# First attention with the batch outside: one weight split, values for four head pairs at once, one output projection a batch, layer norm within the loop

## The edit

The batch is now the outer loop and the head pair the inner one. All weights are split once, ahead of the steps. A batch of x is loaded two batches ahead, turned on TensorE within the steps and split by ScalarE and VectorE. Values are projected as three products of parts for 128 positions and four head pairs (512 columns) at once, one such tile a step. The weighed values of all eight pairs are kept in zT, and the output projection runs once a batch, in the second step of the next batch, summing the pairs in the bank. VectorE then adds 2x, and the batch's layer norm is spread over the steps that follow, its Newton steps on GpSimd; SyncE stores the result to resid and work. The steps are run in rounds of 16 (two batches). Within a step the order on TensorE, VectorE and ScalarE is new: scores 0 and 1 come one behind the other, and so do scores 2 and 3.

```diff
-    xT = sb("xT", [P, NB * SEQ])
-    w_all = sb("w_all", [P, 3, HEADS * DK])
...
-    w_parts = sb("w_parts", [P, 2, 2, 2 * P], F32R)
+    w_parts = sb("w_parts", [P, 2, 3, HEADS * DK], F32R)
...
+    w_in = probsT[:, :, :, :, :].rearrange("p u h t q -> p (u h t q)")[:, 0:3 * HEADS * DK].rearrange("p (i c) -> p i c", i=3)
+    zT = sb("zT", [P, PAIRS, SEQ])
+    x_sum = sb("x_sum", [P, SEQ])
...
+        def store_norm(b):
+            wait_apart(sp, tiles_normed, b + 1, passed_sp)
+            for store in (resid, work):
+                sp.dma_start(batch_tiles(store, b), x_sum[:, :]).then_inc(ln_done, 16)
...
+        def project(n, s, which):
+            u, pair = (s >> 3) & 1, s & 7
+            if which == 1:
+                pe.wait_ge(qk_split, 2 * n + 1)
+            elif not isinstance(n, int):
+                pe.wait_ge(v_taken, n + 3)
+            elif n > 0:
+                pe.wait_ge(v_taken, 2 if n == 1 else min(n + 3, STEPS))
+            multiply_parts(lambda a: w_parts[:, a, which, pair * P:(pair + 1) * P], lambda b: x_parts[:, u, b, :])\
+                .then_inc(qk_ready, 1)
...
+        def multiply_v(half, t):
+            at = (half & 1) * SEQ
+            multiply_parts(lambda a: x_parts[:, (half >> 1) & 1, a, t * P:(t + 1) * P], lambda b: w_parts[:, b, 2, at:at + SEQ])\
+                .then_inc(v_ready, 1)
...
-        def project_out(n):
-            pe.wait_ge(z_taken, n + 1)
+        def project_out(b):
+            if not beyond_first(b):
+                pe.wait_ge(wo_loaded, 16)
+            pe.wait_ge(z_taken, PAIRS * b + PAIRS)
             for t in range(TILES):
-                last = nc.tensor.matmul(bank[:, HEADS_OUT, t * P:(t + 1) * P], zT[:, t * P:(t + 1) * P],
-                                        wo_all[:, n >> 4, :] if isinstance(n, int) else
-                                        wo_all[:, bass.ds((n >> 4) & (PAIRS - 1), 1), :].rearrange("p c d -> p (c d)"),
-                                        start=True, stop=True)
+                for pair in range(PAIRS):
+                    last = nc.tensor.matmul(bank[:, HEADS_OUT, t * P:(t + 1) * P], zT[:, pair, t * P:(t + 1) * P],
+                                            wo_all[:, pair, :], start=(pair == 0), stop=(pair == PAIRS - 1))
             last.then_inc(y_ready, 1)
...
+        def step(i, s, past, more):
+            n = ROUND * i + s
+            scores(n, s, 0)
+            scores(n, s, 1)
+            if past:
+                if s & 7 == 1 and past > 1:
+                    project_out(2 * i + (s >> 3) - 1)
+                turn_probs(n - 1, 2)
+                if more >= 3:
+                    project_v(i, s, more)
+                turn_probs(n - 1, 3)
+            else:
+                first_v(0)
+                first_v(1)
+            if more:
+                project(n + 1, s + 1, 0)
+            if past:
+                weigh_v(n - 1, s - 1, 0)
+            scores(n, s, 2)
+            scores(n, s, 3)
+            turn_probs(n, 0)
+            if more:
+                project(n + 1, s + 1, 1)
+            turn_probs(n, 1)
+            if not past:
+                first_v(2)
+                first_v(3)
+            if s & 7 == 1 and more > 8:
+                turn_x(i, (s >> 3) + 1)
+            if past:
+                weigh_v(n - 1, s - 1, 1)
...
+        def add_y(b):
+            dve.wait_ge(y_ready, b + 1)
+            if not beyond_first(b):
+                dve.wait_ge(work_loaded, 16 * (NB // X_LOAD))
             else:
-                dve.wait_ge(y_taken, n)
-            acc = resid[:, bass.ds((n & (NB - 1)) * TILES, TILES), :].rearrange("p t d -> p (t d)")
...
+            nc.vector.scalar_tensor_tensor(x_sum[:, :], batch_tiles(work, b), 2.0, bank[:, HEADS_OUT, :],
+                                           ALU.mult, ALU.add).then_inc(y_taken, 1)
...
+        def step(i, s, past, more):
+            n = ROUND * i + s
+            turns_out = s & 7 == 1 and past > 1
+            row_max(n, 0)
+            if turns_out:
+                row_max(n, 1)
+                reciprocal(n, 0)
+                reciprocal(n, 1)
+                add_y(2 * i + (s >> 3) - 1)
+            if past:
+                take_ptA(n - 1, s - 1, 2)
+            if not turns_out:
+                row_max(n, 1)
+                reciprocal(n, 0)
+            if past:
+                take_ptA(n - 1, s - 1, 3)
+            if turns_out:
+                if more:
+                    split_low(n + 1, s + 1, 0)
+            else:
+                if more:
+                    split_low(n + 1, s + 1, 0)
+                reciprocal(n, 1)
+            row_max(n, 2)
+            take_ptA(n, s, 0)
+            row_max(n, 3)
+            take_ptA(n, s, 1)
+            reciprocal(n, 2)
+            if more:
+                split_low(n + 1, s + 1, 1)
+            if s & 7 == 1 and more > 8:
+                split_x(i, (s >> 3) + 1)
+            reciprocal(n, 3)
+            if past:
+                take_z(n - 1, s - 1)
+            if turns_out:
+                tile_stats(2 * i + (s >> 3) - 1)
+            if s & 7 == 2 and past > 2:
+                tile_moments(2 * i + (s >> 3) - 1)
...
+        def step(i, s, past, more):
+            n = ROUND * i + s
+            turns_out = s & 7 == 1 and past > 1
+            if not past:
+                take_v(1, 0, 0)
+            exponent(n, 0)
+            if turns_out:
+                exponent(n, 1)
+            if past:
+                take_ptB(n - 1, s - 1, 2)
+                if more >= 3:
+                    take_v(n + 4, v_half(s), v_tile(s))
+                take_ptB(n - 1, s - 1, 3)
+            else:
+                take_v(2, 0, 1)
+            if more:
+                take_high(n + 1, s + 1, 0)
+            if not turns_out:
+                exponent(n, 1)
+            exponent(n, 2)
+            take_ptB(n, s, 0)
+            if more:
+                take_high(n + 1, s + 1, 1)
+            take_ptB(n, s, 1)
+            if not past:
+                take_v(3, 0, 2)
+                take_v(4, 0, 3)
+            if s & 7 == 1 and more > 8:
+                take_x(i, (s >> 3) + 1)
+            exponent(n, 3)
...
-        def split_inputs(n, u):
-            wait_apart(pool, in_loaded[u], 16 * (n - u) + 32, passed_pool)
-            if not (isinstance(n, int) and n < 2):
...
+        def step(i, s, past, more):
+            n, b = ROUND * i + s, 2 * i + (s >> 3) - 1
+            there = past > 9
+            normalise(n, 0)
+            normalise(n, 1)
+            if there and s & 7 == 2:
+                seed(b)
+                newton(b, 0)
+            if there and s & 7 == 3:
+                newton(b, 2)
+            normalise(n, 2)
+            normalise(n, 3)
+            if there and s & 7 == 2:
+                newton(b, 1)
+            if there and s & 7 == 3:
+                norm_batch()
...
+def run_steps(engine, step):
+    for s in range(ROUND):
+        step(0, s, s, STEPS - 1 - s)
+    with engine.Fori(1, STEPS // ROUND - 1) as i:
+        for s in range(ROUND):
+            step(i, s, STEPS, STEPS)
+    for s in range(ROUND):
+        step(STEPS // ROUND - 1, s, STEPS, ROUND - 1 - s)
...
```

More of the change, by code:

```diff
@@ L24 @@
 STEPS = PAIRS * NB
+HALF = PAIRS // 2
 LAYERS = 2
@@ L102, in global_attention @@
     probsT = sb("probsT", [P, 2, 2, TILES, SEQ])
[L103 to L110, removed]
-    const_loaded = sem("const_loaded")
[L113 to L123, removed]
+    w_in = probsT[:, :, :, :, :].rearrange("p u h t q -> p (u h t q)")[:, 0:3 * HEADS * DK].rearrange("p (i c) -> p i c", i=3)
+    zT = sb("zT", [P, PAIRS, SEQ])
+    x_sum = sb("x_sum", [P, SEQ])
+    stats = sb("stats", [P, TILES, 6])
+    mv = sb("mv", [P, TILES, 2])
+    var = sb("var", [P, TILES])
+    rstd = sb("rstd", [P, TILES])
+    tmp = sb("tmp", [P, TILES])
+    const_loaded = sem("const_loaded")
+    w_loaded = [sem(f"w_loaded{i}") for i in range(3)]
+    wo_loaded = sem("wo_loaded")
+    x_loaded = [sem("x_loaded0"), sem("x_loaded1")]
+    work_loaded = sem("work_loaded")
+    w_high = sem("w_high")
+    w_split = sem("w_split")
+    xt_ready, xt_high, xt_split = sem("xt_ready"), sem("xt_high"), sem("xt_split")
+    qk_ready, qk_high, qk_split = sem("qk_ready"), sem("qk_high"), sem("qk_split")
+    v_ready, v_taken = sem("v_ready"), sem("v_taken")
     scores_ready = sem("scores_ready")
@@ L151, in _ @@
[L151 to L158, removed]
@@ L160, in _ @@
-        sp.wait_ge(w_loaded, 64)
+        load_x(0, 0)
+        for i, w in enumerate((w_q, w_k, w_v)):
+            sp.dma_start(w_in[:, i, :].rearrange("d (h k) -> d h k", k=DK), w.rearrange("h d k -> d h k")).then_inc(w_loaded[i], 16)
+        load_x(1, 1)
+        sp.dma_start(wo_all[:, :, :], w_o.rearrange("(c p) d -> p c d", p=P)).then_inc(wo_loaded, 16)
+        for i in range(NB // X_LOAD):
+            n = slice(i * X_LOAD, (i + 1) * X_LOAD)
```

(244 more changed lines are left out.)

87 lines of the change are left out of this document (38 added, 49 removed).

## The program it belongs to

```
def attn(x, w_q, w_k, w_v, w_o):           # 16 heads of 64
    q = einsum('bsd,hdk->bhsk', x, w_q)
    k = einsum('bsd,hdk->bhsk', x, w_k)
    v = einsum('bsd,hdk->bhsk', x, w_v)
    weights = softmax(einsum('bhqk,bhmk->bhqm', q, k) / sqrt(64))
    z = einsum('bhqm,bhmk->bhqk', weights, v)
    return x + reshape(z, (b, s, 1024)) @ w_o

x = layernorm(x + attn(x, ...))            # changed here
x = layernorm(x + two_local_layers(x, ...))
```

## The kernel as it stood

| what | before |
|---|---|
| time, median of 3 runs | 3760.88 us (3759.45 to 3760.99) |
| span of the profiled execution | 3759.1 us |
| TensorE (PE) busy | 3364.1 us (89%) |
| VectorE (DVE) busy | 2419.6 us (64%) |
| ScalarE (ACT) busy | 2243.3 us (60%) |
| GpSimd (POOL) busy | 2116.6 us (56%) |
| 140 to 1700 us, all in the first attention | PE busy 1560.0 of 1560 us, granted clock 1.00 |
| one exponential, 128x512 (L383) | mean 684 ns, and 203 ns for reading its sum |
| one ScalarE copy of a turned tile (L377) | mean 597 ns |
| one row maximum of two heads (L293) | mean 1220 ns |

### One profiled run, no edit

How to read it: one execution, slowest core, us unless ns; L and a number is a source line. 1 busy time by engine, 2 the same in 40 slices (tenths; PEclk the granted TensorE clock), 3 DMA queues, 4 the chain that set the end, 5 groups by cost and what they waited for, 6 DMA issues and landing times. The chain is left out here.

```text
span 3759.1 us, 81281 instructions
## 1 busy us (share of the span) xinstructions
PE 3364.1 (89%) x26048; PEld 2135.8 (57%) x26048; DVE 2419.6 (64%) x4524; ACT 2243.3 (60%) x6041; POOL 2116.6 (56%) x2856
## 2 busy tenths in 40 slices
PE   7999999999999999999964888888878888888882
PEld 4666666666666666666632555555555555555551
DVE  4666666666666666666664666666656666666755
ACT  5666666666666666666643555665555655655651
POOL 3555555555555555555523666666656666666650
PEclk9999999999999999999987999999999999999996
DMA  3010010010000100100101110111110111110101
GB/s 98 29 34 29 29 34 29 31 33 29 32 31 29 34 29 29 34 29 29 34 5 46 26 25 13 25 25 25 25 32 24 26 25 25 25 24 13 25 20 45
DMA packets 110332, 111.77 MB, mean 30 GB/s; under 512 B 15922, under 2 KB 85084, under 8 KB 108252
## 3 DMA queue, kind: packets, MB, share of 16 engines
q1 hardware_dynamic: 110300, 111.38, 10.8%
HBM read 10.69 MB, written 4.19 MB: 4 GB/s over the span
## 5 line engine op out<-in xcount | busy, mean ns | idle before, releaser
L424 POOL TENSOR_SCALAR probs<-probs,rec 128x512 f32<-128x512 f32 x1024 | 696.8, 693 | 812.1 <-DVE rec L298 812.1
L293 DVE TENSOR_REDUCE negmax<-bank 128x2 f32<-128x1024 f32 x512 | 624.6, 1220 | 559.2 <-PE bank L206 559.2
L383 ACT ACTIVATE probs<-bank,negmax 128x512 f32<-128x512 f32 x1024 | 691.9, 684 | 23.5 <-DVE negmax L293 14.6
L377 ACT ACTIVATE probsT<-bank 128x512 f32<-128x512 f32 x512 | 305.7, 597 | 482.6 <-PE bank L216 482.2
L216 PE MATMUL bank<-ident,probs 128*128 128x128 f32 x4096 | 560.4, 280 | 2.6 <-POOL probs L424 2.0
L216 PEld LDWEIGHTS bank<-ident,probs 128*128 128x128 f32 x4096 | 438.2, 141 | 192.3 <-POOL probs L424 98.0
L206 PE MATMUL bank<-kT,qT 64*128 64x512 f32 x3072 | 499.1, 428 | 0.0
L229 PE MATMUL bank<-probsT,v 128*64 128x512 f32 x2048 | 495.8, 605 | 0.9 <-DVE resid L316 0.9
L1262 POOL TENSOR_TENSOR probs<-probs,rec 128x1024 f32<-128x1024 f32 x128 | 242.8, 1897 | 326.3 <-DVE rec L1119 326.3
L206 PEld LDWEIGHTS bank<-kT,qT 64*128 64x128 f32 x3072 | 256.2, 185 | 200.1 <-issue 150.6
L989 ACT ACTIVATE probs<-bank,negmax 128x128 f32<-128x128 f32 x1024 | 359.3, 381 | 5.8 <-DVE negmax L1113 4.7
(11 more groups left out here) (110 smaller groups left out, 5972.4 us busy)
## 6 DMA issues: line engine op xcount, KB each, us to landing
x_slot<-xT SPq DMA_DIRECT2D x128, 256.0 KB, 2.3
w_slot<-w_all SPq DMA_DIRECT2D x128, 192.0 KB, 2.4
v_mix<-v SPq DMA_DIRECT2D x32, 512.0 KB, 4.5
v_mix<-v SPq DMA_DIRECT2D x32, 384.0 KB, 6.3
x_slot<-work SPq DMA_DIRECT2D x32, 256.0 KB, 5.3
probsT<-in_L_attn_x SPq DMA_DIRECT2D x8, 512.0 KB, 7.3
out<-resid SPq DMA_DIRECT2D x2, 2048.0 KB, 8.7
wqkv_l<-in_L_ffn_wqkv SPq DMA_DIRECT2D x2, 768.0 KB, 6.4
```

Source lines behind the costliest of these rows:

```text
L293: nc.vector.tensor_reduce(negmax[:, t, :], bank[:, 2 * (t % 2):2 * (t % 2) + 2, :], AX_X, ALU.max, negate=True).then_inc(max_ready, 1)
L377: nc.scalar.activation(probsT[:, u, 1, :, t * P:(t + 1) * P], bank[:, 5, :].rearrange("p (k q) -> p k q", q=P), ACT.Copy).then_inc(ptB_tak ...
L383: last = nc.scalar.activation(probs[:, t, h, :], bank[:, 2 * (t % 2) + h, :], ACT.Exp, bias=negmax[:, t, h:h + 1], accum_out=sums[:, t, h: ...
L424: nc.gpsimd.tensor_scalar(probs[:, t, h, :], probs[:, t, h, :], rec[:, t, h:h + 1], 1.0, ALU.mult, ALU.mult).then_inc(normed, 1)
```

## Expected

TensorE was taken as the limit in the first attention. Sixteen batches at +80 us, the start at -17 us and the end at -32 us gave together +31 us: 3790 us predicted, range 3710 to 3835 us.

## Measured

The edit cost 2.6% of the run time.

The changed kernel takes 3859.71 us (median of 4 runs, 3852.72 to 3860.64) against 3760.93 us for the kernel before (4 runs, 3759.45 to 3761.65). The ratio is 1.026, 95% interval 1.0245 to 1.0274. The prediction was 3790 us with a range to 3835 us: the direction was right, the loss of 99 us was over three times the 29 us forecast.

A forecast was written before the change was run, and what follows sets the result against it.

The forecast's parts named there:

- TensorE bounds the steps: First attention: TensorE is busy throughout, one step (head pair of one batch) taking 14.80 us, eight steps 118.4 us.
- two waits a step: Second-head bank: free about 4.4 us after scores(0) began, wanted at 3.9 us; again at tile 1's turn; 0.95 us a step.
- 14.8 - 1.0 - 0.25 + 0.95: Step length: present step, less output projection, less value projection's saving, plus waits; eight of these in a batch.
- One value tile a step as three products of parts: Value projection on TensorE: 1.09 us of the step becomes about 0.85 us, so 0.25 us goes.
- The output projection of a batch at once: TensorE, once a batch: same products, about 1 us a step either way, 7.9 us a batch; hides the first wait, -0.5 us.
- the length of a batch: Eight steps plus 7.9 + 0.4 - 0.5 give 123.8 us; with allowance, 5.0 us over 118.4, +80 us for 16.
- Turning x: TensorE, within the steps: turning x adds 0.4 us a batch.
- The shorter start: Before first scores, at 41.77 us before: one x and two weight loads ahead, 20 us and a slow first step, -17 us.
- The end: Between 1944.76 and 1989.96 us only layer norm and copies run; one batch's norm and store remain, about 13 us: -32 us.
- The way to the other side: Second-head bank waits hidden by longer back-to-back scores and turns: batch about 117 us, kernel near 3690 us; faster given 0.33.

## Review

### Why the prediction had the direction and missed the size

The changed kernel took 3859.71 us against 3760.93 us; 3790 us was predicted, in a range of 3710 to 3835 us. The main cause of the loss is waits of TensorE made by the order within the engines' lists, 103 us in all. With layer norm's operations moved to later steps in GpSimd's list the kernel took 3810.17 us, 50 us less; with the order of scores, exponentials and copies undone as well it took 3756.84 us, another 53 us less and no different from before (ratio 0.9992, 0.9983 to 1.0002). The split holds for this order of undoing: with scores, exponentials and copies put back alone the kernel took 3843.61 us, only 16 us less, because the norm's wait then grew. The prediction saw the first of the two causes and not the second.

- TensorE bounds the steps, 14.80 us each: right. It was busy all of the time there before, and what the experiments gave back came from its waits.
- The new order would cost two waits a step for the bank into which TensorE turns the second head's probabilities and which ScalarE copies out behind two exponentials: right in place and mechanism. The prediction had 0.95 us for both. It had the bank free 4.4 us after the scores began and wanted at 3.9 us. In the trace scores begin at 1002.59 us, the second head's turn comes at 1006.96 us, 4.4 us later, and could have come at 1006.25 us, 3.7 us after them (worked out: eight turns take 0.84 us from their start to the next group's, so the four of 1005.83 us take 0.42). That is about 0.7 us of delay a wait, 0.54 us of it idle, 1.4 us a step. In return the paired scores take 1.6 us instead of twice 0.89, which was not foreseen. The two misses nearly cancel: the regular step came out at 14.38 us where the sum gave 14.8 - 1.0 - 0.25 + 0.95 = 14.5. With both orders undone and the norm out of the way it is 13.9 us, so 0.5 us a step comes back and not 1.4: the same groups in the unpaired order take some 0.9 us more, an estimate from the two step lengths. On the whole kernel it is 53 us.
- One value tile a step as three products of parts, about 0.85 us instead of 1.09: right, 0.79 us from its start to the next group's in the regular step.
- The output projection of a batch at once costs about the same and hides one wait: right. It takes 7.3 us once a batch, and that step takes 21.2 us, 6.8 us more than a regular one where 7.4 us had been forecast.
- The failed step is the length of a batch, forecast as 123.8 us. (The 5.0 us over 118.4 us that were then counted for each batch give 123.4 us: less than the sum, not the allowance on top of it that they were called.) A batch took 126.2 or 127.5 us, and 128.5 to 129.4 us where the loop branches back. The sum had no term for layer norm within the steps; the prediction priced the norm only behind the last batch. GpSimd's list puts the norm's first operation ahead of the division of the probabilities of tiles 2 and 3, and its input comes at the end of VectorE's step. GpSimd stood 6.36 us and TensorE 3.04 us, and the step in which TensorE waits took 17.0 or 18.2 us instead of 14.38. Moved to later steps, the same operations cost 0.1 us a batch, and the kernel took 3810.17 us, 50 us less. A batch was then 123.7 us, which is the forecast's sum, though partly by luck: regular steps and the projection were shorter than forecast, the step that turns x longer.
- Turning x was put at 0.4 us a batch. The step that has it takes 16.1 us, 1.75 us more than a regular one, in 14 batches some 25 us. In the last batch, which turns no x, the same step takes 15.0 us, so the turning is 1.1 us of it; the turn waits for the key split to free its bank. Rounds of 16 steps were not priced at all: where the loop of rounds branches back, a step takes 16.6 to 17.5 us, 2.2 to 3.1 us more than a regular one, five times. The cost of neither was tested by a run; both are read from the trace. In the kernel with both causes put right they are larger, 2.2 us a batch for turning x (16.3 against 14.1 us) and 17 us for the five branches, some 48 us together (an estimate from that trace): that is where most of what the two ends won has gone.
- The shorter start was forecast as -17 us with a slow first step in it. The first scores came 22.9 us earlier, and the first step took 16.6 us instead of 11.3, together -17.6 us. The end, forecast as -32 us, was -31.5 us (46.1 us from the last sum to the next load before, 14.6 us after). Both right.
- The way to the other side, that longer scores and turns hide the waits: it did not occur. Scores back to back took 1.6 us a pair instead of twice 0.89 us, which lengthens the waits.

Together, in the profiled executions: -22.9 us at the start and -31.5 us at the end, and 91.8 + 22.9 + 31.5 = 146 us more in the steps and their drain, where +80 us had been forecast (for the steps alone; the first one was counted with the start).

### What to carry to other kernels

When work is moved into a loop to fill an engine that is half idle, price it by the place in that engine's list and by when its input is ready, not by its busy time: the norm's operations on GpSimd cost 50 us where they stood ahead of a division that TensorE needed, and nearly nothing when they began one step later and were spread over four. In a pipeline of engines that each keep their order, write down for each bank when it is wanted and what stands ahead of the copy that frees it; here reordering ScalarE alone moved the wait and gave 12 us, reordering TensorE alone gave nothing, and both together brought 53 us. Where two such waits are in a row, try them together as well as singly: here one taken away alone gave 50 us, the other alone 16 us, both 103 us, since the wait that was left grew.

### What the runs showed of the hardware

The same wait has two prices. In the changed kernel TensorE stands 3.0 us once a batch, in the step in which it waits for GpSimd (the norm step); behind 7 of these 15 waits the granted clock falls, behind 8 it does not. These are the stretches of two such steps (start and end, length, busy time and number of instructions for PE, PEld, DVE, ACT and POOL, then the granted clock, DMA share and GB/s):

```profile
1087.00:1090.00 3.00, 0.22 (x2) 0.00 (x0) 0.92 (x1) 1.45 (x4) 1.69 (x7) 1.00 0.00 0
1090.00:1092.00 2.00, 1.74 (x9) 1.74 (x9) 0.58 (x1) 0.00 (x0) 2.00 (x4) 0.52 0.00 0
```

```profile
1219.00:1221.00 2.00, 2.00 (x14) 1.73 (x14) 1.95 (x4) 1.50 (x3) 1.44 (x6) 1.00 0.00 0
```

In the first the granted clock is 0.52 behind the wait, close to the level of 1.2 GHz, the eight turns behind the wait take 1.97 us, and the step is 18.2 us long; in the second, whose wait ends at 1217.76 us, the clock stays at 1.00, the eight turns take 1.33 us, and the step is 17.0 us long. The clock thus adds 1.2 us to a 3 us wait or nothing. With the order of scores, exponentials and copies put back and the norm left in place, the waits were 3.7 us long and the clock fell behind all 15, as here:

```profile
1092.00:1094.00 2.00, 2.00 (x9) 1.10 (x7) 0.00 (x0) 2.00 (x6) 0.76 (x5) 0.50 0.00 0
```

A dependent chain of small operations on GpSimd goes at 0.38 us a link for 4 values a partition: 0.20 us of operation and 0.18 us until the next one starts.

```profile
1088.18 0.20 POOL L530 TENSOR_TENSOR tmp<-tmp,var 128x4 f32<-128x4 f32 x1 [0.18 <-POOL tmp L528]
```

Long unrolled rounds are not free where the loop branches back. In the changed kernel's timeline of TensorE nothing but "issue" explains 1.41 us there:

```profile
1029.48 1.94 PE L266 MATMUL bank<-probsT,v 128*64 128x512 f32 x8
1032.83 1.66 PE L240 MATMUL bank<-kT,qT 64*128 64x512 f32 x12 [1.41 <-issue]
```

By the page of the profile the instruction queues moved 122 and 116 packets, against 16 and 16 in the kernel before, where a loop turn held two steps and TensorE showed no such gap. The Trainium skill, "Runtime: NRT & Kernel Launch", section "Instruction fetch mechanics", says that a taken branch whose target is outside the instructions held on the engine forces a fetch before execution goes on. The gap and the packets agree with that; no run here changed the length of a round, so it was not shown to be the cause.
